# Moving the router product ahead of the state product, and the second norm behind the next image's score masks, in a fused retention and mixture-of-experts kernel

## The chip, the cores and the metric

The kernel runs on one core of one Trainium2 chip. The metric is device time in microseconds (us) of one execution; less is better. Five engines work side by side, each through its own instructions in order: PE (TensorE, matmuls), DVE (VectorE), ACT (ScalarE), POOL (GpSimd) and SP (SyncE, which here only issues DMAs). They wait for each other on semaphores.

## The reference

For each of 32 images: patches of a 3x224x224 picture are projected to 196 tokens of 256 numbers, position and bias are added, and 128 text tokens are appended (S = 324 tokens). Then come one retention block and one block of 8 experts, in which each expert chooses its 81 best tokens of each image.

```
h = concat(patches(x) @ W_embed + b + pos, txt)            # 32 x 324 x 256
n = layernorm(h)
q, k, v = per-head projections of n                         # 8 heads of 32
ret = groupnorm(((q k^T) * decay) v) * gn_w + gn_b          # causal, decay per head
g = n @ W1
h = h + (g * sigmoid(g) + ret) @ W2
n2 = layernorm(h)
probs = softmax(n2 @ gate_w^T)                              # 8 experts
g, m = top_k(probs over the 324 tokens, 81)                 # per image and expert
h = h + scatter_add(g * (gelu(n2[m] @ w1[e]) @ w2[e]))
```

## The kernel before

**Order of the work.** `plan()` writes one list of steps, and each engine walks through this list and issues its part of each step. The front part of the list (`attention_steps`) treats the images one after the other. Image i has the steps `("attn", i, p)`: p = 0 embed, 1 turn the normed rows, 2 project q, 3 the gated product and its tanh, 4 the state product (keys times values of the two picture chunks), 5 scores A, 6 scores B, 7 retain, 8 rows (and the squares and the group norm), 9 turn the normed rows, 10 the product with W2, 11 the split of the second norm's result in two f16 halves, 12 the router product of the *next* image. Steps 0 to 4 of image i+1 are woven into 8 to 12 of image i. Beside these stand `norm1` and `post` (the residual add), and `norm2`, the second layernorm of image i.

**The router in two parts.** The logits of an image are a "near" part (from the normed input, `route_near` on PE and `take_near` on DVE) and a "far" part (from the W2 product). Scores A wait for `c_near`, because scores overwrite PSUM bank 3 in which the near part stands.

**Groups.** The experts work on groups of images, of sizes 2, 4, 4, 4, 4, 4, 4, 4, 2. While group g goes through the retention block, the 8 experts of group g-1 run. `plan()` strews the expert steps (`gather`, `mm1` x 8, `mm2` x 4, `back` for each expert) between the front steps by the gaps in `GAP` and the costs in `COST`; `opens()` says at which front step the next eight experts may start. A "calm" group (1 to 6) spreads its top-k rounds (`choose`) over two images. `with_exponentials` puts the softmax's exponential (`exp`, on ACT) and its sum and division (`prob`, on DVE) of groups 2 to 7 behind the first later `mm1` step with f = 1, and at the latest straight ahead of `turnp`, the PE step that turns the probabilities and waits for `c_prob`.

**Buffers that make engines wait.** `mm1` step f writes PSUM bank f % 2, and may start when the gelu of f-2 (ACT, L1041) has read it. The gelu writes `h1f`, which has two pairs; it waits until the DVE has made the low half (L1418, `split`) of the pair before the last. `split` of an odd step f is held back (`owed`) until the DVE comes to the next `gather`, `mm1` or `mm2` step. `gather(e+1)` waits for the gelus of expert e's f = 0 and 1. `keep_clock` sends dummy matmuls (L809, up to the first expert window) by `WARM`.

At the start, ACT's queue carries W_embed, the small weights, W1 and W2; SP's carries image 0, text 0, position, bias and the decay constants.

## Time and profile before

| what | value |
|---|---|
| median of 3 runs | 1917.38 us (1915.35 to 1919.94) |
| the profiled execution, its own time | 1916.5 us |
| its span, first to last instruction | 1913.4 us |
| outside the span | 3.1 us |
| mean granted TensorE clock | 0.957 |
| busy, share of the span | PE 87%, DVE 70%, ACT 41%, POOL 40% |

The rows further down come from the profiled execution. A row of the timeline is one instruction, or several that follow each other closely on one engine. Its bracket says how long the engine had been idle before it, and whose result ended that.

### The profile page before, as it was taken

How to read it: one execution, taken by the hardware profiler on the slowest of the kernel's cores; microseconds unless marked ns; L12 is line 12 of the kernel's file. 1: busy time of each engine (PE TensorE's matmuls, PEld its weight loads, DVE VectorE, ACT ScalarE, POOL GpSimd, SP SyncE). 2: the span in 40 equal slices, each digit the busy share in tenths (PEclk: the TensorE clock that was granted, in tenths of full speed). 3: DMA queues.
4: the chain of work that ended last, by engine and by line, in shares of the span. 5: the costliest groups of instructions: out<-in, count | busy, mean ns of one | idle time of the engine just before them, and what ended most of it. 6: DMA issues, size and time to landing. Idle time of an engine off the chain costs nothing. (4 is left out here: it accounts for less than half of the span.)

```text
span 1913.4 us, 38597 instructions
## 1 busy us (share of the span) xinstructions
PE 1657.8 (87%) x15178; PEld 1284.4 (67%) x15178; DVE 1333.6 (70%) x3507; ACT 786.9 (41%) x1486; POOL 766.2 (40%) x598
## 2 busy tenths in 40 slices
PE   3876777668998899899998999989988999799887
PEld 2544666557776677677776777667767777566676
DVE  3778787896688777966687668866796567654332
ACT  0221343433443344434443444344444445255464
POOL 0100322125442464335432554246533553365364
PEclk9988888889999999999999999999999999899999
DMA  9975588648876798768874887589876875356575
GB/s 130 199 151 96 84 194 201 138 139 170 172 172 150 147 195 171 165 112 181 178 173 100 182 182 174 141 158 188 183 150 129 175 160 158 97 166 176 146 235 148
DMA packets 215469, 304.64 MB, mean 159 GB/s; under 512 B 60642, under 2 KB 189882, under 8 KB 196858
## 3 DMA queue, kind: packets, MB, share of 16 engines
q1 hardware_dynamic: 139186, 123.86, 37.7%
q10 hardware_dynamic: 20552, 135.65, 21.2%
q0 software_dynamic: 55552, 42.68, 14.1%
q8 instruction: 120, 1.97, 0.4%
q14 instruction: 59, 0.48, 0.1%
HBM read 242.52 MB, written 59.41 MB: 158 GB/s over the span
## 5 line engine op out<-in xcount | busy, mean ns | idle before, releaser
L902 PE MATMUL pf<-xin,wr 128*128 128x324 f16 (+1 forms) x3456 | 486.3, 289 | 66.4 <-ACT h1f L1041 61.2
L1574 POOL DMA_INDIRECT out_dram<-y,slout x200 | 354.9, 1775 | 414.9 <-ACT y L1069 266.8
L924 PE MATMUL pf<-h,wr 128*128 128x324 f16 (+1 forms) x3456 | 464.5, 292 | 0.0
L902 PEld LDWEIGHTS pf<-xin,wr 128*128 128x128 f16 x3456 | 311.7, 98 | 197.9 <-issue 58.4
L924 PEld LDWEIGHTS pf<-h,wr 128*128 128x128 f16 x3456 | 320.4, 100 | 112.7 <-issue 0.3
L1559 POOL DMA_INDIRECT xg<-x_split,idx x256 | 276.7, 1081 | 259.1 <-DVE idx L1390 170.9
L1041 ACT ACTIVATE h1f<-pf,wsc 128x324 f32<-128x324 f32 (+1 forms) x576 | 277.1, 497 | 236.0 <-PE pf L902 174.7
L1418 DVE SCALAR_TENSOR_TENSOR h<-h1f,wsc,h 128x648 f16<-128x648 f32 (+1 forms) x288 | 250.3, 879 | 150.6 <-ACT h L1049 148.0
L1058 ACT COPY yT<-pf 128x324 f32<-128x324 f32 (+1 forms) x144 | 56.9, 398 | 367.5 <-PE pf L924 367.5
L661 PE MATMUL pa<-we,xt 128*98 128x256 f32 x768 | 176.2, 387 | 0.0
L1049 ACT ACTIVATE h<-h1f,wsc 128x648 f16<-128x648 f32 (+1 forms) x216 | 167.4, 775 | 7.0
L661 PEld LDWEIGHTS pa<-we,xt 128*98 128x98 f32 x768 | 166.3, 245 | 2.4
L1209 DVE TENSOR_TENSOR sc<-pa,cst 98x784 f32<-98x784 f32 (+1 forms) x96 | 98.4, 1053 | 49.4 <-PE pa L745 49.4
L1069 ACT ACTIVATE y<-pf,gs 128x256 f32<-128x256 f32 (+1 forms) x200 | 79.1, 462 | 97.8 <-PE pf L935 97.8
L1264 DVE TENSOR_REDUCE ss<-sq 128x16 f32<-128x512 f32 x64 | 32.3, 546 | 121.9 <-ACT sq L1027 121.3
L1529 POOL TENSOR_SCALAR s<-s,undo,gn 128x324 f32<-128x324 f32 x64 | 43.7, 764 | 179.8 <-DVE s L1236 172.3
L785 PE MATMUL pa<-w2g,oT 128*128 128x264 f32 (+2 forms) x512 | 97.8, 346 | 14.9 <-DVE oT L1279 14.9
L1543 POOL TENSOR_TENSOR kt<-xh,cst 98x512 f32<-98x512 f32 x32 | 44.5, 1392 | 138.1 <-DVE xh L1135 115.6
L745 PE MATMUL pa<-qT,kT 32*98 32x98 f32 (+1 forms) x1536 | 60.2, 292 | 42.5 <-DVE near L1292 41.6
L785 PEld LDWEIGHTS pa<-w2g,oT 128*128 128x128 f32 x512 | 78.8, 198 | 24.6 <-DVE oT L1279 17.4
L745 PEld LDWEIGHTS pa<-qT,kT 32*98 32x98 f32 (+1 forms) x1536 | 48.5, 191 | 59.3 <-issue 53.5
L1534 POOL TENSOR_TENSOR xhl<-xs,xhl 128x768 f16<-128x768 f32 x32 | 66.8, 2086 | 42.7 <-ACT xhl L1034 32.8
(165 smaller groups left out, 2159.0 us busy)
## 6 DMA issues: line engine op xcount, KB each, us to landing
wr<-w_split ACTq DMA_DIRECT2D x128, 1024.0 KB, 6.6
xt<-in_x_dram SPq DMA_DIRECT2D x160, 196.0 KB
xt<-in_x_dram SPq DMA_DIRECT2D x96, 189.0 KB
w_split<-wr SPq DMA_DIRECT2D x16, 1024.0 KB, 5.0
raw<-in_L_ffn_w_dram SPq DMA_DIRECT2D x24, 512.0 KB, 8.6
xe<-in_x_dram SPq DMA_DIRECT2D x32, 196.0 KB
out_dram<-h SPq DMA_DIRECT2D x32, 196.0 KB
x_split<-xhl SPq DMA_DIRECT2D x32, 196.0 KB
```

The costliest lines, as they stand in the source:

```text
L661: last = pe.matmul(pa[0:HP, 0, D * c:D * (c + 1)], patches(xt, j, c), we[:, j, :], start=j == 0, stop=j == ES - 1)
L745: last = pe.matmul(pa[0:n, r, o:o + n], kT[a, hf, t0:t0 + n], qT[a, hf, t0:t0 + n], start=True, stop=True)
L785: last = pe.matmul(pa[:, bank, o:o + d1 - d0], oT[:, hf, t0:t0 + P], w2g[:, hf, d0:d1], start=hf == 0, stop=hf == DH - 1)
L902: last = pe.matmul(pf[:, m % 2, 0:n], wr[:, e % 2, 0, wp, o:o + P], xin[:, e % 2, hf, xp, 0:n], start=k == 0, stop=k == 5)
L924: last = pe.matmul(pf[:, 2 + dh, 0:n], wr[:, e % 2, 1, wp, o:o + P], hidden(e)[:, hp, f, :], start=k == 0, stop=k == 3 * FO - 1)
L1041: act.activation(h1f[:, m // 2 % 2, m % 2, 0:n], pf[:, m % 2, 0:n], ACT.Gelu, scale=wsc[:, e % NE, 0:1])\
L1049: act.activation(hidden(e)[:, 0, f - 1:f + 1, :], h1f[:, m // 2 % 2, :, 0:n], ACT.Copy, scale=wsc[:, e % NE, 1:2]).then_inc(c_hh, 1)
L1069: act.activation(y[0:n, e % 2, c, :], pf[0:n, bank, o:o + D], ACT.Copy, scale=gs[0:n, group_of(e) % 2, e % NE, c:c + 1]).then_inc(c_y, 1)
L1209: return dve.tensor_tensor(dst, src, m, ALU.mult)
L1418: dve.scalar_tensor_tensor(hidden(e)[:, 1, f - 1:f + 1, :], pair, scale, hi, ALU.mult, ALU.subtract)\
L1559: pool.indirect_dma_start(out=xg[0:CAP, e % 2, s, :], out_offset=None, in_=scr_x[g % 3][0:SIZES[g] * S], in_offset=bass.IndirectOffsetOnAx ...
L1574: pool.indirect_dma_start(out=out_rows, out_offset=bass.IndirectOffsetOnAxis(ap=slout[0:n, g % 2, e % NE, c:c + 1], axis=0), in_=y[0:n, e ...
```

## The change

Six things are edited.

1. `state(i)` writes PSUM bank 2 instead of bank 0, and so no longer waits for `c_s2` (the gated product read out of banks 0 and 1) but for `c_far` of the image before. Scores A take over the wait for `c_s2`.
2. `route_near(i)` and `take_near(i)` stand in step 4 of image i itself, ahead of the state product; before they were step 12 of image i-1.
3. `norm2(i-1)` and step 11 of i-1 stand behind step 7 of image i (behind the score masks, and behind the top-k rounds put there), but at the end of a group still behind step 4 of the next image, where they now follow the state product.
4. Steps 11 and 12 with gaps 1 and 2 become one gap of 3; 3 dummy matmuls before each step 12 go. `opens()` is set to step 4 of the image with s = 2 for a calm group.
5. W1 and W2 are loaded through SP's queue, behind image 0 and its text, not through ACT's.
6. Three waits around `turn_index` are moved to fit.

```
-GAP = {1: 1, 2: 5, 3: 3, 4: 4, 5: 3, 6: 5, 7: 4, 8: 3, 9: 5, 10: 3, 11: 1, 12: 2}
-WARM = {1: 3, 2: 10, 3: 4, 4: 7, 6: 7, 7: 5, 8: 3, 10: 9, 12: 3}
+GAP = {1: 1, 2: 5, 3: 3, 4: 4, 5: 3, 6: 5, 7: 4, 8: 3, 9: 5, 10: 3, 11: 3}
+WARM = {1: 3, 2: 10, 3: 4, 4: 7, 6: 7, 7: 5, 8: 3, 10: 9}
...
         choose(i, "mask")
+        if s:
+            put(0, ("norm2", i - 1))
+            put(0, ("attn", i - 1, 11))
         put(GAP[8], ("attn", i, 8), i, 8)
...
-        put(0, ("norm2", i), i, "norm2")
+        choose(i, "norm2")
         if more:
             put(GAP[4], ("attn", i + 1, 4), i, 4)
         elif g:
             choose(i, 4)
-        put(GAP[11], ("attn", i, 11))
+        if i + 1 == FIRST[g + 1]:
+            put(0, ("norm2", i))
+            put(0, ("attn", i, 11))
+        put(GAP[11], ("gap", i))
         if g and s == 0 and not calm(g - 1):
             put(0, ("index", g - 1))
-        put(GAP[12], ("attn", i, 12))
...
-    if step[0] != "attn" or GROUP[step[1]][0] == 0 or GROUP[step[1]][1] != 1:
+    if step[0] != "attn" or GROUP[step[1]][0] == 0:
         return step[0] == "rest"
-    return step[2] == (12 if calm(GROUP[step[1]][0] - 1) else 7)
+    g, s = GROUP[step[1]]
+    return (s, step[2]) == ((2, 4) if calm(g - 1) else (1, 7))
...
                 def state(i):
                     pe.wait_ge(c_kt, i + 1)
-                    pe.wait_ge(c_s2, i + 1)
+                    if i:
+                        pe.wait_ge(c_far, i)
...
-                            last = pe.matmul(pa[:, 0, o:o + P], kt[0:HP, c, P * hf:P * (hf + 1)],
+                            last = pe.matmul(pa[:, 2, o:o + P], kt[0:HP, c, P * hf:P * (hf + 1)],
...
                     elif p == 4:
+                        route_near(i)
                         state(i)
-                        if i == 0:
-                            route_near(0)
                     elif p == 5:
                         pe.wait_ge(c_state, 2 * i + 1)
+                        pe.wait_ge(c_s2, i + 1)
                         pe.wait_ge(c_near, i + 1)
...
                     elif p == 4:
+                        take_near(i)
                         dve.wait_ge(M_ST, i + 1)
```

**PE, between the gated product of image 14 and its scores A.** L725 (L736 in the changed file) is the gated product, L735 (L747) the state product, L800 (L812) the router product, L902 (L917) `mm1`, L935 (L950) `back`, L745 (L757) the scores. Before:

```order
L725 MATMUL pa<-xT,aw 128x324 x12
L902 MATMUL pf<-xin,wr 128x324 x12
L935 MATMUL pf<-cst,yT 128x128 x4
L935 MATMUL pf<-cst,yT 68x128 x2
L902 MATMUL pf<-xin,wr 128x324 x6
L735 MATMUL pa<-xh,kt 128x128 x4
L902 MATMUL pf<-xin,wr 128x324 x12
...
L800 MATMUL pa<-gate,xT 128x8 x2
L902 MATMUL pf<-xin,wr 128x324 x18
L745 MATMUL pa<-qT,kT 98x98 x16
```

After:

```order
L736 MATMUL pa<-xT,aw 128x324 x12
L917 MATMUL pf<-xin,wr 128x324 x18
...
L812 MATMUL pa<-gate,xT 128x8 x2
L747 MATMUL pa<-xh,kt 128x128 x4
L917 MATMUL pf<-xin,wr 128x324 x18
L897 MATMUL pf<-ident,xg 128x81 x16
L939 MATMUL pf<-h,wr 128x324 x12
L757 MATMUL pa<-qT,kT 98x98 x16
```

The router product now precedes the state product directly, and more expert work (one gather and one `mm2` step) lies between them and the scores.

**ACT, around the exponential of group 3, in image 14.** `lexp` is the exponential, L1058 (L1068) the copy of the experts' second product, L1022 (L1032) the copy behind retain, L1000 to L1002 (L1010 to L1012) three copies of picture columns, L1069 (L1079) the weighing of `back`. Before:

```order
L1049 ACTIVATE h<-h1f,wsc 128x648
L1086 ACT_TABLE_LOAD
L1086 ACTIVATE lexp<-ldif 128x96
L1058 COPY yT<-pf 128x324 x2
L967 DMA wr<-w_split 128x4096
L1022 COPY rT<-pa 128x648
L1000 COPY xt<-xt 32x196x2
L1001 COPY xt<-xt 32x196x2
L1002 COPY xt<-xe 32x196x2
L1041 ACT_TABLE_LOAD
L1041 ACTIVATE h1f<-pf,wsc 128x324 x2
```

After:

```order
L1032 COPY rT<-pa 128x648
L1010 COPY xt<-xt 32x196x2
L1011 COPY xt<-xt 32x196x2
L1012 COPY xt<-xe 32x196x2
L1096 ACT_TABLE_LOAD
L1096 ACTIVATE lexp<-ldif 128x96
L1079 ACTIVATE y<-pf,gs 128x256 x2
L1079 ACTIVATE y<-pf,gs 68x256
L1051 ACT_TABLE_LOAD
L1051 ACTIVATE h1f<-pf,wsc 128x324 x2
```

The exponential has moved behind retain of image 14. The same holds for groups 2 to 6 (images 10, 14, 18, 22 and 26); for group 7 it stays ahead of retain.

**DVE, behind the score masks of image 15.** L1219 are the masks, L1372 to L1375 a top-k round, L1123 to L1139 the inverse root, `xs` the second norm's result, L1424 a `split`, L1274 the sums of squares of the rows. After the change:

```order
L1219 TENSOR_TENSOR sc<-pa,cst 128x4x2x128
...
L1375 MATCH_REPLACE val<-top,val 32x331
L1123 TENSOR_SCALAR va<-mv 128x3
...
L1139 SCALAR_TENSOR_TENSOR rs<-rt,rs 128x3
L1329 TENSOR_TENSOR lg<-far,rs 128x24
L1145 TENSOR_SCALAR xs<-h,mv,rs 128x256 x3
L1424 SCALAR_TENSOR_TENSOR h<-h1f,wsc,h 128x648
L1274 TENSOR_REDUCE ss<-sq 128x16
```

Before, the rows from `va` to `xs` stood between the gated product's read-out and the state mask; the masks of image 15 were followed by three rounds and then at once by the sums of squares. In images without rounds, the norm follows the masks directly.

## Rows read from the trace of the kernel before

**Rows 1.** Windows: length, busy us of PE, PEld, DVE, ACT, POOL; PEclk, DMA, GB/s.

```profile
300.00:400.00 100.00, 67.88 (x641) 58.10 (x639) 86.81 (x225) 39.23 (x73) 24.55 (x19) 0.86 0.76 168
755.00:962.00 207.00, 194.34 (x1774) 150.73 (x1772) 151.99 (x403) 90.62 (x168) 96.73 (x74) 0.98 0.77 161
376.00:378.00 2.00, 1.77 (x4) 1.46 (x5) 1.69 (x11) 0.00 (x0) 0.00 (x0) 0.50 1.13 124
```

**Rows 2.** A wait of PE over the whole span: us in total, times, longest.

```profile
PE pa L745 <- DVE near L1292: 41.6, 14, 5.1
```

**Rows 3.** PE's waits from 755 to 962 us, one group of four images.

```profile
PE pf L902 <- ACT h1f L1041: 5.8, 5, 1.8
PE pa L745 <- DVE near L1292: 2.8, 1, 2.8
PE pa L868 <- DVE pack L1377: 2.2, 1, 2.2
PE pf L882 <- ACT h1f L1041: 1.1, 1, 1.1
PE pa L735 <- DVE s L1236: 0.7, 1, 0.7
```

**Rows 4.** Timeline, the exponential of group 3 and the turn of its probabilities.

```profile
756.75 1.28 ACT L1086 ACT_TABLE_LOAD   x1
758.99 2.36 DVE L1346 TENSOR_TENSOR prob<-lexp,lrec 128x96 f32<-128x96 f32 x1
766.55 0.46 PE L856 MATMUL pa<-cst,prob 98*32 98x98 f32 x3
768.78 1.28 ACT L1041 ACT_TABLE_LOAD   x1
```

**Rows 5.** The probabilities' product over the span: ns min/median/max.

```profile
L1346 DVE TENSOR_TENSOR prob<-lexp,lrec x9: 209/258/2362, 141.8 to 1713.5; 128x96 f32<-128x96 f32 x7, 128x48 f32<-128x48 f32 x2
```

**Rows 6.** Timeline of ACT, DVE and PE behind retain of image 16.

```profile
876.97 0.70 ACT L1022 COPY rT<-pa 128x648 f32<-128x648 f32 x1 [1.74 <-PE pa L760]
881.43 1.01 DVE L1264 TENSOR_REDUCE ss<-sq 128x16 f32<-128x512 f32 x2 [7.05 <-ACT sq L1027]
885.37 0.68 DVE L1217 TENSOR_TENSOR h<-pa,posb 98x512 f32<-98x512 f32 x1
885.72 3.70 PE L902 MATMUL pf<-xin,wr 128*128 128x324 f16 x24
885.92 1.19 ACT L1069 ACTIVATE y<-pf,gs 128x256 f32<-128x256 f32 x3 [4.25 <-PE pf L935]
887.43 0.86 DVE L1418 SCALAR_TENSOR_TENSOR h<-h1f,wsc,h 128x648 f16<-128x648 f32 x1
910.91 0.81 ACT L1034 CAST xhl<-xs 128x768 f16<-128x768 f32 x1
```

**Rows 7.** Timeline, first and last of the second norm's instructions, image 16.

```profile
906.32 0.16 DVE L1113 TENSOR_SCALAR va<-mv 128x3 f32<-128x3 f32 x1
908.88 1.06 DVE L1135 TENSOR_SCALAR xs<-h,mv,rs 128x256 f32<-128x256 f32 x3
```

**Rows 8.** Timeline, the near product and POOL's subtraction in image 15.

```profile
806.36 3.10 DVE L1292 TENSOR_TENSOR near<-near,std 128x24 f32<-128x24 f32 x1
807.08 2.33 POOL L1534 TENSOR_TENSOR xhl<-xs,xhl 128x768 f16<-128x768 f32 x1
```

**Rows 9.** Timeline, top-k rounds behind the masks of image 15, and retain's copy.

```profile
818.00 0.48 DVE L1364 MAX8 top<-val 32x8 f32<-32x331 f32 x1
819.58 0.49 DVE L1364 MAX8 top<-val 32x8 f32<-32x331 f32 x1
822.41 0.70 ACT L1022 COPY rT<-pa 128x648 f32<-128x648 f32 x1 [1.74 <-PE pa L760]
```

**Rows 10.** Timeline, scores A of image 1.

```profile
94.67 1.66 PE L745 MATMUL pa<-qT,kT 32*98 32x98 f32 x32 [4.17 <-DVE near L1292]
```

**Rows 11.** Timeline, DVE at the end of the first embed.

```profile
34.92 0.69 DVE L1217 TENSOR_TENSOR h<-pa,posb 98x512 f32<-98x512 f32 x1 [3.23 <-issue]
```

More of the change, by code:

```diff
@@ L597, in _ @@
                 load_text(0)
+                for m in range(DH):
+                    sp.dma_start(aw32[:, RG + m, :, :], W1.rearrange("(h p) d -> p h d", h=DH)[:, :, P * m:P * (m + 1)])\
+                        .then_inc(d_mats, 16)
+                for hf in range(DH):
+                    sp.dma_start(w2g[:, hf, 0:D], W2[P * hf:P * (hf + 1), :]).then_inc(d_mats, 16)
                 sp.dma_start(posb[0:HP, :, :], pos[0].rearrange("(c p) d -> p c d", c=2)).then_inc(d_pos, 16)
@@ L828, in attention @@
                     elif p == 4:
+                        route_near(i)
                         state(i)
-                        if i == 0:
-                            route_near(0)
                     elif p == 5:
                         pe.wait_ge(c_state, 2 * i + 1)
+                        pe.wait_ge(c_s2, i + 1)
                         pe.wait_ge(c_near, i + 1)
+                        g, s = GROUP[i]
+                        if g and s == 1 and not calm(g - 1):
+                            pe.wait_ge(c_idx, g)
                         scores(0, 0)
@@ L848, in attention @@
                         mix(i)
-                    elif p == 12 and i + 1 < B:
-                        route_near(i + 1)
                 def turn_choice(g):
@@ L864, in turn_index @@
                         pe.wait_ge(c_rn, 2 * FIRST[g + 1] + 4)
+                    elif g + 1 < NG:
+                        pe.wait_ge(c_near, FIRST[g + 1] + 2)
                     else:
-                        pe.wait_ge(c_far, min(FIRST[g + 1] + 1, B))
+                        pe.wait_ge(c_far, B)
                     n = NE * SIZES[g]
@@ L988, in load_attention_weights @@
                             act.dma_start(aw32[a, k, :, a], w.rearrange("(h r) d e -> r d h e", h=DH)[r]).then_inc(d_weights, 16)
-                    for m in range(DH):
-                        act.dma_start(aw32[:, RG + m, :, :], W1.rearrange("(h p) d -> p h d", h=DH)[:, :, P * m:P * (m + 1)])\
-                            .then_inc(d_mats, 16)
-                    for hf in range(DH):
-                        act.dma_start(w2g[:, hf, 0:D], W2[P * hf:P * (hf + 1), :]).then_inc(d_mats, 16)
                 def take_left(i):
@@ L1238, in attention @@
                     elif p == 4:
+                        take_near(i)
                         dve.wait_ge(M_ST, i + 1)
                         dve.tensor_tensor(sbd[:, :, :, :].rearrange("p h u e -> p (h u) e"),
-                                          pa[:, 0, :].rearrange("p (k e) -> p k e", k=4),
+                                          pa[:, 2, :].rearrange("p (k e) -> p k e", k=4),
                                           bd.unsqueeze(1).broadcast_to([P, 4, P]), ALU.mult).then_inc(c_state, 1)
@@ L1251, in attention @@
                                 .then_inc(c_w2G, 1)
-                            take_near(0)
                     elif p == 5:
@@ L1281, in attention @@
                         last.then_inc(c_oT, 1)
-                    elif p == 12 and i + 1 < B:
-                        take_near(i + 1)
                 def take_near(i):
@@ L1384, in index @@
                         dve.wait_ge(M_RT, FIRST[g + 1] + 2)
-                    elif g + 1 < NG:
-                        dve.wait_ge(M_NEAR, FIRST[g + 1] + 2)
                     if g >= 2:
```

## Prediction

> **What bounds the kernel now.** I read the windows first: from 755 to 962 us, one steady group of four images, PE is busy 194.3 of 207.0 us, DVE 152.0 and ACT 90.6 [rows 1]. So PE sets the time there, and only what makes it stand still counts. Between 300 and 400 us, where the expert weights are prepared as well, DVE is busy 86.8 of 100 us and PE 67.9: DVE sets the time [rows 1]. Then the waits of PE. Over the span it stood 41.6 us in 14 waits for the near part of the router [rows 2]. In the steady group its waits add up to 12.6 us: 5.8 for gelus in five pieces (one of 1.8, one of 1.5, three of 0.8), 2.8 for the near part, 2.2 for the choice (`pack`), 1.1 for gelus before a gather, 0.7 for the gated product's read-out [rows 3]. Last the timeline around these waits. The near product itself lasted 3.10 us, to 809.46, while POOL's subtraction of step 11 ran to 809.41 [rows 8]: the second norm right before it had set that subtraction off.
>
> I count "steady groups" as those whose exponential comes late after the change: groups 2 to 6, in images 10, 14, 18, 22 and 26, that is five, about 1,035 us. Times behind retain are written R + t, R being the end of retain.
>
> **1. What is removed (steady part).** The near part and the state no longer stand behind the second norm and the subtraction it sets off, the state no longer waits for the read-out, two steps instead of none lie between `mm1` 7 of a group's last expert and the next gather, and the hi half of step 11 leaves the run of `mm1` ahead of scores A: 2.8 + 0.7 + 1.1 + 0.8 = 5.4 us per group [rows 3], times 5: **-27 us**. This is nearly certain. After the change the near product follows the gated read-out, when POOL is at its 1.2 us of gated work; should it be held up, scores A still lie three `mm1`, a gather and an `mm2` step behind.
>
> **2. The exponential (steady part).** This is an effect that the change's words don't name. The expert steps fall otherwise between the front steps, and the first `mm1` with f = 1 behind `soft` now comes after `turnp`. So the exponential is put right ahead of `turnp`, behind retain and ACT's copies. PE cannot pass `turnp` until the probabilities are there, and everything of PE is queued behind it: `back`, `mm1`, rows, embed. Today the turn follows retain at once, at 766.55, and the probabilities had been ready five microseconds before. In the new order: ACT's copies end at R + 2.2 (768.78 against 766.55); the table load takes 1.28, to R + 3.5; the probabilities' product starts 0.96 behind the end of the load (758.03 to 758.99), at R + 4.45 [rows 4]; it takes 0.26 [rows 5], so the turn starts at R + 4.7. PE stands 4.7 us, five times: **+23.5 us**. Bounds: 4.2 and 7 each (the 2.36 us of one product [rows 5]).
>
> By the table load's row, the exponential followed with no gap. The Trainium skill (ScalarE: Activation LUTs, What ACT_TABLE_LOAD costs) states about 1.38 us of drain beside 1.28 us of load for each switch of sets. With it the wait would be 6.1 us and the sum 7 us higher. The trace does not show it.
>
> **3. The rest of these images (s = 0).** The three rounds of top-k start only when the turned values are there: copied at R + 5.7, rounds of 1.58 [rows 9] to R + 10.4, a held-back split 0.9, the row sums and group norm 3.94 (881.43 to 885.37), one more round 1.58, then 2.06 until the next split and 0.86 for it [rows 6]: R + 19.8, and a gelu 0.5 behind it. PE needs 8.8 for `back`, two `mm1`, rows and embed (876.91 to 885.72 holds the same pieces) and 3.5 for four `mm1` [rows 6]: R + 4.7 + 0.3 + 12.3 = R + 17.3. Today a gather does not follow; now `gather` stands there and wants the gelu of the step two before: 3.0 us of waiting, and 0.4 for the product with W2 behind it. Today's 1.5 us goes [rows 3]. +1.9, five times: **+9.5**, bounds 0 and +15.
>
> **4. Images with s = 1.** Behind the masks DVE has three rounds, then the second norm, and ACT's step 11 stands in front of `back`, the gelus and the squares. The rounds start 4.3 before R (818.00 against 822.35) and end at R + 0.45 [rows 9]. The norm takes 3.6 with POOL busy beside it [rows 7], 3.1 here: R + 3.55. ACT then does the hi half 0.81, the weighing 1.19 [rows 6], two gelus, a copy and the squares: sums at R + 7.9, group norm done R + 11.9, the last round and the pack R + 13.85. PE, done with embed at R + 8.9, waits for the pack 4.9 us. After a wait of this length the clock falls: in a window behind one it was 0.50 of full speed, the lower of its two levels (1.2 against 2.4 GHz) [rows 1], and the scores took 1.66 us [rows 10]; I add 1.4. (In part 3 the same is hidden in the next wait.) Against 2.2 for the pack and 1.8 for the gelu today [rows 3]: +2.3, five times: **+11.5**, bounds -5 and +17.
>
> **5. Images with s = 2 and 3, ten of them.** DVE idles 7.05 us before the row sums [rows 6]; the norm fits into that and costs nothing by itself. But ACT gets hi half and weighing in front of the squares, 0.81 + 1.19: the sums start at R + 4.5 + 2.0 = R + 6.5 instead of R + 4.5, the next image's residual input at R + 10.45, and the split of steps f = 4 and 5, which is held back behind both, ends at R + 13.4; the gelu that needs its buffer is done at R + 13.9 [rows 6]. PE comes to the gather at R + 8.8 + 3.5 = R + 12.3: 1.6 us of waiting, and 0.5 at the W2 product, whose input stands behind three splits. Against 0.8 today: +1.3, ten times: **+13**. Below: 0 each, if the squares are not late. Above: 2.2 each.
>
> **6. Images 0 to 9.** PE's near waits sum to 41.6 less 14 in the steady part, so some 27 us [rows 2]. But DVE sets the time here, and its work is the same. In image 1 scores A would start 4.2 us earlier [rows 10], but then the norm of 3 us stands in the way of the row sums, where DVE has nearly no idle time. Worked through, images 0 to 3 win 0.7, 0.3, 1.4 and 1.2; for the other six I take the better half of what they could, some 7. **-11**, bounds -22 and +4.
>
> **7. The end and the start.** Images 30 and 31, whose exponential is not late: +1.3 each as in part 5, less 0.7 for the read-out: **+2**, bounds -4 and +6. W1 and W2 move behind image 0 in another queue; the bytes are the same. DVE stood idle 3.2 us at the end of the first embed [rows 11], so that much delay of W1, W2, position and bias is hidden: **0**, bounds -1 and +1.5; without that cover each microsecond would count. Nine dummy matmuls less: they stood in waits, 0.
>
> **Sum**: -27 + 23.5 + 9.5 + 11.5 + 13 - 11 + 2 = +21.5. The profiled execution took 1916.5 us, 0.9 below the median of the runs; that gives 1938, and 1939 against the median.
>
> **The rivals.** (a) *The norm is hidden and nothing grows late behind it*: faster. Its place is the DVE's idle time behind the masks. For it: 7.05 us idle, 41% ACT load. Against it: ACT and DVE go in order, and a gather now follows the run of four `mm1`. Parts 3, 4 and 5 then give 0 to 3 together instead of 34: 1905. It decides when their sum falls under 12 us, 0.6 us for each of 20 images. (b) *Nothing measurable*: half of part 5, part 6 at -18: 1915 to 1920. (c) *Cold clock and a busy DVE*: each wait over 4 us costs its 1.4 to 1.9 us of slow matmuls unhidden, and images 0 to 9 give back nothing: +9 + 11, 1959. (d) *The exponential is not late* (what the change's words say): parts 2 and 3 fall away, 1906. Against it stands the written order of ACT; I give it next to nothing.
>
> The Trainium skill (SBUF — State Buffer, SBUF: two separate sides) states that DVE and GpSimd share a port pair as an exclusive lock, for DVE instructions with two SBUF inputs too. The trace agrees [rows 8]. By that rule the moved subtraction (2.33 us) could stop the group norm's chain of small products, where it stopped the near product before. By my times it runs from R + 4.4 to R + 6.7 with s = 1, ahead of the chain at R + 7.9. Should it land on it, part 4 grows by up to 11 us: this is within (c).
>
> **Chances.** Forecast (1922 to 1950) 0.52, (c) and above 1950 0.17, (b) 0.09, (a) with (d) 0.22. A measurement of this kernel tells 0.2%, 3.8 us, from no change. Faster by more 0.21, within 0.07, slower by more 0.72. The range leaves out one tenth on each side: 1903 to 1959; the forecast's own is 1922 to 1950.
>
> **What would show it.** The turn of the probabilities waits 4 to 6 us in images 10, 14, 18, 22 and 26, with the probabilities as releaser: part 2. Scores A wait for neither near part nor state: part 1. Gathers wait for gelus once per image, 1 to 3 us: parts 3 and 5. The pack wait grows to 4 or 5 us: part 4. PE busy between 300 and 400 us above 70: part 6. The sum is wrong above all if the squares are not late, or if the first 400 us gain all of their waits.

## The result, and the profile after

The changed kernel took 1991.13 us (median of 4 runs, 1987.57 to 1992.89) against 1917.81 us of the kernel before, measured beside it (4 runs, 1915.35 to 1919.94). The ratio is 1.038, with a 95% interval of 1.036 to 1.0401: 73 us slower. The forecast was 1938 us with a range of 1903 to 1959. So the direction was right, and the size was missed by 53 us; the measured time lies 32 us above the range.

In the profiled execution the span grew from 1913.4 to 1987.8 us, by 74.4. First the page's busy times of the changed kernel.

```profile
PE 1693.2 (85%) x15169; PEld 1304.5 (66%) x15169; DVE 1306.7 (66%) x3507; ACT 787.1 (40%) x1486; POOL 769.5 (39%) x598
```

The same row of the kernel before has 1657.8 us for PE. The number of matmuls is nearly the same (nine dummy matmuls fewer), yet they took 35.4 us more. So only 39.0 of the 74.4 us are standing still; the rest is in the main the same work at a lower clock (0.937 on average, 0.957 before). PE's busy time also differs between executions of the same work: 1657.8 us in the kernel before, 1664.3 in the one that differs from it only in the queue of two loads (the last but one of the experiments). Two windows, to be held against [rows 1] (length, busy us of PE, PEld, DVE, ACT, POOL; PEclk, DMA, GB/s):

```profile
300.00:400.00 100.00, 69.49 (x588) 60.32 (x588) 83.77 (x227) 37.50 (x68) 22.21 (x18) 0.78 0.76 161
800.00:1022.00 222.00, 201.23 (x1772) 153.63 (x1772) 148.21 (x402) 90.66 (x167) 93.88 (x72) 0.95 0.74 151
```

The steady group takes 222 us instead of 207. PE is busy 6.9 us longer in it, and its mean clock is 0.95 instead of 0.98. VectorE has less work than before (148.2 against 152.0), and the time still grew: it is not the bound here. PE's waits in that group, to be held against [rows 3]:

```profile
PE pf L897 <- ACT h1f L1051: 5.7, 6, 1.7
PE pf L917 <- ACT h1f L1051: 5.1, 1, 5.1
PE pa L869 <- DVE prob L1354: 4.7, 1, 4.7
PE pa L883 <- DVE pack L1385: 4.7, 1, 4.7
PE pa L797 <- DVE oT L1289: 0.6, 2, 0.5
```

They sum to 20.8 us instead of 12.6. The waits for the near part and for the read-out are gone (part 1). The probabilities (part 2), the pack (part 4) and the gathers (parts 3 and 5) stand where the forecast put them. The second row, one wait of 5.1 us in `mm1` for the gelu, stands nowhere in the forecast.

The timeline shows two of these waits, the turn of the probabilities in image 14 and the pack in image 15 (start, duration; in brackets the idle time and its releaser):

```profile
797.43 1.28 ACT L1096 ACT_TABLE_LOAD   x1
798.73 0.28 ACT L1096 ACTIVATE lexp<-ldif 128x96 f32<-128x96 f32 x1
799.66 0.26 DVE L1354 TENSOR_TENSOR prob<-lexp,lrec 128x96 f32<-128x96 f32 x1
799.97 0.72 PE L869 MATMUL pa<-cst,prob 98*32 98x98 f32 x3 [4.70 <-DVE prob L1354]
...
866.02 0.34 PE L883 MATMUL pa<-cst,pack 32*81 32x32 f32 x1 [4.69 <-DVE pack L1385]
```

The exponential followed the table load after 0.02 us, so the drain of 1.38 us that the Trainium skill states (ScalarE: Activation LUTs, What ACT_TABLE_LOAD costs) does not show here either: 4.70 us is what the row gave, 6.1 what the page would have given.

Now the wait that was missed, at the end of each group. This is the timeline around it in image 17 (VectorE, ScalarE, POOL and PE; rows between are left out):

```profile
995.67 0.21 DVE L1300 TENSOR_TENSOR near<-near,std 128x24 f32<-128x24 f32 x1
995.80 0.68 DVE L1252 TENSOR_TENSOR sbd<-pa,cst 128x512 f32<-128x512 f32 x1
...
996.86 0.16 DVE L1123 TENSOR_SCALAR va<-mv 128x3 f32<-128x3 f32 x1
...
999.44 1.05 DVE L1145 TENSOR_SCALAR xs<-h,mv,rs 128x256 f32<-128x256 f32 x3
1000.52 0.83 ACT L1044 CAST xhl<-xs 128x768 f16<-128x768 f32 x1 [5.65 <-DVE xs L1145]
...
1001.26 0.95 ACT L1051 ACTIVATE h1f<-pf,wsc 128x324 f32<-128x324 f32 x2
...
1001.84 1.74 PE L917 MATMUL pf<-xin,wr 128*128 128x324 f16 x6 [5.06 <-ACT h1f L1051]
```

The softmax behind a group's last image needs that image's norm, so there it is not moved behind the masks: norm and step 11 are written right behind step 4 (the last lines of the loop in the diff). ScalarE is handed the cast at once, and stands 5.65 us until VectorE has made the norm (996.86 to 1000.49). The gelus of the `mm1` that PE has just done are queued behind that cast, and PE's next `mm1` needs their buffer: it stands 5.06 us. This happens at the end of five groups, at 557.94, 779.50, 1001.84, 1220.52 and 1442.27 us, and with 7.36 us at the end of group 1, at 339.43.

A wait of the same kind stands at another place, behind the score masks of image 7. There VectorE comes to the moved norm only behind a split and three rounds of top-k, and ScalarE's cast waits for it:

```profile
414.22 0.15 DVE L1123 TENSOR_SCALAR va<-mv 128x3 f32<-128x3 f32 x1
417.16 0.83 ACT L1044 CAST xhl<-xs 128x768 f16<-128x768 f32 x1 [4.99 <-DVE xs L1145]
418.35 0.99 PE L917 MATMUL pf<-xin,wr 128*128 128x162 f16 x6 [7.36 <-ACT h1f L1051]
```

The near product itself took 0.21 us, against 3.10 before [rows 8]: the subtraction no longer holds it up.

The clock was lost behind such waits, in these windows of two microseconds (same columns):

```profile
976.00:978.00 2.00, 2.00 (x9) 1.13 (x8) 1.86 (x8) 0.00 (x0) 0.00 (x0) 0.50 1.04 322
1002.00:1004.00 2.00, 2.00 (x14) 1.30 (x12) 1.96 (x2) 0.59 (x2) 1.08 (x1) 0.50 0.80 328
1088.00:1090.00 2.00, 2.00 (x9) 1.15 (x9) 1.68 (x7) 0.14 (x1) 0.00 (x0) 0.50 0.07 15
1022.00:1024.00 2.00, 1.95 (x11) 1.66 (x12) 1.39 (x4) 0.24 (x1) 0.00 (x0) 0.61 0.05 12
```

Each follows a wait: 1.7 us of a gather, 5.1 of `mm1`, 4.7 of the pack, 4.7 of the probabilities. In the first three PE is fully busy at 0.50, the lower of its two levels; in the last it is busy 1.95 of 2.00 us, at 0.61 on average.

The start of the turn of the probabilities marks each group, and so dates the loss:

| turn of group | before | after | after less before |
|---|---|---|---|
| 0 | 149.30 | 146.36 | -2.9 |
| 1 | 359.84 | 357.97 | -1.9 |
| 2 | 560.99 | 578.15 | +17.2 |
| 3 | 766.55 | 799.97 | +33.4 |
| 4 | 973.43 | 1022.05 | +48.6 |
| 5 | 1179.32 | 1240.64 | +61.3 |
| 6 | 1386.55 | 1462.45 | +75.9 |
| 7 | 1608.93 | 1690.24 | +81.3 |

Against the kernel before nothing is lost up to 358 us; then each group loses 13 to 19 us up to group 6's turn.

### The profile page after: what moved, and what is told of

It is laid out like the page before. It is cut to its first block and busy times, and to the rows that moved or that the text cites. A ratio compares the mean times of both kernels' runs of the same rounds, so it can differ in the third digit from the quotient of the medians.

```text
span 1987.8 us, 38578 instructions
## 1 busy us (share of the span) xinstructions
PE 1693.2 (85%) x15169; PEld 1304.5 (66%) x15169; DVE 1306.7 (66%) x3507; ACT 787.1 (40%) x1486; POOL 769.5 (39%) x598
## 5 line engine op out<-in xcount | busy, mean ns | idle before, releaser
L917 PE MATMUL pf<-xin,wr 128*128 128x324 f16 (+1 forms) x3456 | 504.9, 298 | 80.7 <-ACT h1f L1051 71.5
L1580 POOL DMA_INDIRECT out_dram<-y,slout x200 | 344.9, 1725 | 382.0 <-ACT y L1079 309.6
L917 PEld LDWEIGHTS pf<-xin,wr 128*128 128x128 f16 x3456 | 323.9, 101 | 223.6 <-ACT h1f L1051 72.7
L1424 DVE SCALAR_TENSOR_TENSOR h<-h1f,wsc,h 128x648 f16<-128x648 f32 (+1 forms) x288 | 238.5, 832 | 155.1 <-ACT h L1059 152.0
L1068 ACT COPY yT<-pf 128x324 f32<-128x324 f32 (+1 forms) x144 | 57.1, 398 | 317.2 <-PE pf L939 317.2
L1219 DVE TENSOR_TENSOR sc<-pa,cst 98x784 f32<-98x784 f32 (+1 forms) x96 | 98.5, 1054 | 86.8 <-PE pa L757 86.8
L1549 POOL TENSOR_TENSOR kt<-xh,cst 98x512 f32<-98x512 f32 x32 | 35.8, 1120 | 290.7 <-DVE xh L1145 276.5
L1540 POOL TENSOR_TENSOR xhl<-xs,xhl 128x768 f16<-128x768 f32 x32 | 53.7, 1679 | 212.8 <-ACT xhl L1044 198.0
L897 PE MATMUL pf<-ident,xg 81*128 81x81 f16 x1024 | 65.2, 212 | 45.6 <-ACT h1f L1051 38.6
L797 PEld LDWEIGHTS pa<-w2g,oT 128*128 128x128 f32 x512 | 81.3, 204 | 33.3 <-DVE oT L1289 25.1
L1535 POOL TENSOR_SCALAR s<-s,undo,gn 128x324 f32<-128x324 f32 x64 | 73.5, 1493 | 68.2 <-DVE s L1246 59.8
L1019 ACT ACTIVATE xT<-pa 128x648 f16<-128x648 f32 x32 | 22.7, 708 | 190.0 <-PE pa L680 189.8
L897 PEld LDWEIGHTS pf<-ident,xg 81*128 81x128 f16 x1024 | 51.8, 105 | 65.7 <-issue 40.5
L1274 DVE TENSOR_REDUCE ss<-sq 128x16 f32<-128x512 f32 x64 | 32.3, 546 | 94.4 <-ACT sq L1037 94.1
```

Of the source, the lines that this page charges most:

```text
L797: last = pe.matmul(pa[:, bank, o:o + d1 - d0], oT[:, hf, t0:t0 + P], w2g[:, hf, d0:d1], start=hf == 0, stop=hf == DH - 1)
L897: last = pe.transpose(turned[:, hf, part, s, 0:CAP], xg[0:CAP, e % 2, s, o:o + P], ident16[0:CAP, 0:CAP])
L917: last = pe.matmul(pf[:, m % 2, 0:n], wr[:, e % 2, 0, wp, o:o + P], xin[:, e % 2, hf, xp, 0:n], start=k == 0, stop=k == 5)
L1219: return dve.tensor_tensor(dst, src, m, ALU.mult)
L1424: dve.scalar_tensor_tensor(hidden(e)[:, 1, f - 1:f + 1, :], pair, scale, hi, ALU.mult, ALU.subtract)\
L1535: last = pool.tensor_scalar(s2b[:, hf, :], s2[:, hf, :], unw, gn[:, 1, hf:hf + 1], ALU.mult, ALU.add)
```

## The experiments

Twelve kernels in three batches. Each ratio is against the kernel before, run beside it (medians 1920.25, 1919.43 and 1917.49 us in the three batches). "Changed kernel" is the one of the diff, 1991 us.

**The exponential put back.** The changed kernel with one condition wider:

```
-        elif owed is not None and not ready and step[0] == "mm1" and step[2] == 1:
+        elif owed is not None and not ready and step[0] in ("mm1", "gather") and step[2] == 1:
```

> The changed kernel (1991 us), with the exponential and the probabilities of a calm group put behind the next gather instead of straight ahead of the turn. Theory A (each late piece costs its wait and then some 2 us of slow clock): five waits of 4.7 us and five times 2 us go, 33 us: 1958. Theory B (PE is held up by the new order of the expert steps anyway, and the wait only moves to the next step): less than 12 us gained, above 1979.

Measured: 1956.25 us (1954.88 to 1957.81), ratio 1.0193 [1.0156, 1.023]. The wait of 4.70 is gone, and PE's busy time fell from 1693.2 to 1675.0 us. So the late exponential cost 35 us: five waits of 4.7, and some 18 us of slow matmuls, less what came back (the next gather now waits 2.9 us instead of 1.3, five times).

**Step 11 of a group's last image behind the free place.**

```
         if i + 1 == FIRST[g + 1]:
             put(0, ("norm2", i))
-            put(0, ("attn", i, 11))
         put(GAP[11], ("gap", i))
+        if i + 1 == FIRST[g + 1]:
+            put(0, ("attn", i, 11))
```

> The changed kernel, with step 11 (ACT's hi half, POOL's and the store's part) of each group's last image moved behind the gap of 3, the second norm itself left where it is. Theory A (ACT stands in front of the gelu, waiting for the norm's result): the five waits of 5.1 us before mm1 and their slow clock go, 7 us each, 35 us: 1956. Theory B (the norm on DVE delays the splits, and the gelu waits for them): less than 12 us gained, above 1979.

Measured: 1950.25 us (1946.18 to 1952.22), ratio 1.0156 [1.0117, 1.0194]. The five waits of 5.1 in `mm1` are gone, one of 2.31 for the masks came in their place in each group, and PE's busy time is 1667.8. The wait that was missed cost 41 us with its clock. That ScalarE's cast stood in its queue ahead of its input is shown as the cause: the norm stayed where it was, and only step 11 moved. Step 11 has POOL's subtraction in it too, but that started at 1001.44, after ScalarE was already at the gelus (1001.26), so it was not what held PE up.

**The second norm back at its old place**, all else as changed. Only the lines of the steps are edited:

```
-        if s:
-            put(0, ("norm2", i - 1))
-            put(0, ("attn", i - 1, 11))
...
-        choose(i, "norm2")
+        put(0, ("norm2", i), i, "norm2")
...
-        if i + 1 == FIRST[g + 1]:
-            put(0, ("norm2", i))
-            put(0, ("attn", i, 11))
+        put(0, ("attn", i, 11))
         put(GAP[11], ("gap", i))
```

> The changed kernel with only the second norm and step 11 put back to where they were before (norm ahead of step 4, step 11 behind it); the exponential stays late. Theory A (the norm's and step 11's new places cost the mm1 wait of 5.1, most of the gathers' 1.7 and half of the pack's growth): some 11 us in each of five periods and a few in the others, 60 us: 1930, with the exponential's 33 us still in it. Theory B (the new order of the expert steps costs the gathers' and the pack's waits whatever the norm does): 35 us, 1956.

Measured: 2006.54 us (2005.26 to 2007.31), ratio 1.0453 [1.0416, 1.049]. Both theories missed: with the norm back the kernel is 15 us slower still. So the norm's new place is a gain in this order too, and the loss is somewhere else. In a group of it (797 to 1022 us) the probabilities still wait 4.7 us, the pack waits 2.6 instead of 4.7 and the gathers of images with s = 2 and 3 wait 0.9 instead of 1.7, but `mm1` waits 4.6, 2.2 and 2.1 us for gelus.

**Only the near part, the state and the loads changed.** The same, with step 11, the free places and the opening of the experts as in the kernel before:

```
-GAP = {1: 1, 2: 5, 3: 3, 4: 4, 5: 3, 6: 5, 7: 4, 8: 3, 9: 5, 10: 3, 11: 3}
+GAP = {1: 1, 2: 5, 3: 3, 4: 4, 5: 3, 6: 5, 7: 4, 8: 3, 9: 5, 10: 3, 11: 1, 12: 2}
...
-        put(0, ("attn", i, 11))
-        put(GAP[11], ("gap", i))
+        put(GAP[11], ("attn", i, 11))
         if g and s == 0 and not calm(g - 1):
             put(0, ("index", g - 1))
+        put(GAP[12], ("gap", i))
...
-    if step[0] != "attn" or GROUP[step[1]][0] == 0:
+    if step[0] not in ("attn", "gap") or GROUP[step[1]][0] == 0 or GROUP[step[1]][1] != 1:
         return step[0] == "rest"
-    g, s = GROUP[step[1]]
-    return (s, step[2]) == ((2, 4) if calm(g - 1) else (1, 7))
+    if calm(GROUP[step[1]][0] - 1):
+        return step[0] == "gap"
+    return step[0] == "attn" and step[2] == 7
```

> The kernel before with its list of steps unchanged, but the router product and its read-out ahead of the state product in step 4, the state in bank 2 and W1 and W2 in the other queue; step 12 is empty. Theory A (the near wait of 41.6 us came from the near part standing behind POOL's subtraction and the state mask): 2.8 + 0.7 us in each of five periods and half of the 37 us of the first images go: 1917 - 17 - 18 = 1882. Theory B (the near part still stands behind the second norm, and DVE sets the time in the first images): only the steady part is gained, 1900 to 1908.

The nine dummy matmuls of step 12 are left out here too. Measured: 1905.18 us (1896.9 to 1910.65), ratio 0.9908 [0.9874, 0.9942]: faster than the kernel before by 1%. Its profiled execution is its slowest, 1910.65 us. Steady groups gain nothing in it: the one from 757.98 to 966.20 us takes 208.2 us, in the kernel before 206.9 (766.55 to 973.40). The waits for the near part and for the read-out are gone from the group; these two are new, and the gelus in `mm1` wait 7.2 us instead of 5.8:

```profile
PE pa L763 <- DVE sc L1215: 2.3, 1, 2.3
PE pa L753 <- DVE sc L1215: 0.7, 1, 0.7
```

What this execution gains stands at the start: the first turn of the probabilities is at 143.22 us instead of 149.30.

Between this kernel and the last there are 101 us, and what differs are `opens`, how the free places are split and one expert step ahead of step 11. From here on the suspect is the opening: it decides where the 3 units of free place fall, and with that how many expert steps stand between any two front steps.

**Both single edits at once** (the first two).

> Both single edits in one kernel: the exponential behind the first gather or first product of the next expert, and step 11 of a group's last image behind the free steps instead of in front of them. Theory A (the two losses lie at different places and each brings its own cold stretch of TensorE, so they add): 1991 - 35 - 41 = 1915 us (1908 to 1922), the waits of 4.7 before the turn of the probabilities and of 5.1 in the first product both gone, PE's busy time near 1650. Theory B (PE is only handed on to the next late release, the pack or the next gather, and what one edit gives back the other has given back already): 1935 to 1950, with longer waits on the pack or in the gathers than 4.7 and 1.7.

Measured: 1930.61 us (1928.76 to 1933.47), ratio 1.0059 [1.0039, 1.0079], 15 us above theory A and 4 below theory B. No wait grew, so theory B is wrong in its cause. The page says where the 15 us are:

```profile
PE 1667.6 (87%) x15169; PEld 1289.1 (67%) x15169; DVE 1305.7 (68%) x3507; ACT 787.7 (41%) x1486; POOL 772.0 (40%) x598
```

PE's busy time fell by 25.6 us from the changed kernel's, not by the 18.2 + 25.4 of the single edits. What it stood still (span less busy) fell by 35.2, more than the 15.8 + 13.6 of the two. So the idle time of both came back in full, and the busy time did not: 18 us of what the two gave back one by one are missing, nearly three times the 6.5 us by which busy time differed for the same work. It is the clock that doesn't add over the two edits; in which matmuls was not looked at.

**And step 11 of the other images behind step 8.**

```
         if s:
             put(0, ("norm2", i - 1))
-            put(0, ("attn", i - 1, 11))
         put(GAP[8], ("attn", i, 8), i, 8)
+        if s:
+            put(0, ("attn", i - 1, 11))
```

> As the kernel with both edits, and for the second to last image of each group step 11 (ScalarE's cast of the new tokens and what follows) stands behind step 8 instead of in front of it; the second norm stays behind the masks. Theory A (the waits of 4.7 on the pack and of 1.7 in the gathers come from ScalarE's cast, which waits for VectorE's norm and holds up the gelus queued behind it): the gathers' waits fall under 0.7, the pack's under 3, 20 to 30 us less than the kernel with both edits, 1885 to 1895. Theory B (these waits come from VectorE's norm itself, which stands in front of the release of the pack and of the gelu's partner): within 5 us of the kernel with both edits, same waits.

Measured: 1964.91 us (1962.1 to 1966.7), ratio 1.0233 [1.0205, 1.0262]: 34 us slower than without it. Both theories missed. The gathers' waits grew from 1.7 to 3.9 us, and the timeline in image 20 shows why:

```profile
1118.14 0.18 DVE L1133 SCALAR_TENSOR_TENSOR rt<-rt 128x24 f32<-128x24 f32 x1
1118.36 3.15 DVE L1135 SCALAR_TENSOR_TENSOR rg<-rt,rg 128x24 f32<-128x24 f32 x1
1119.14 2.32 POOL L1542 TENSOR_TENSOR xhl<-xs,xhl 128x768 f16<-128x768 f32 x1
...
1126.82 0.46 PE L899 MATMUL pf<-ident,xg 81*128 81x81 f16 x8 [3.89 <-ACT h1f L1053]
```

One small product of the group norm, 0.18 us otherwise, took 3.15 and ended at 1121.51, right behind POOL's subtraction (1121.46). In this kernel 18 such products on 128x24 took over 1 us, 53 us together; in the kernel with both edits none did, in the changed kernel two, 3.1 us together. By the rule named ahead of the result (the Trainium skill, SBUF — State Buffer, SBUF: two separate sides), the two engines share a pair of ports that only one of them holds at a time; the trace agrees. Step 11 behind step 8 drops POOL's work onto the chain on which the next gelus depend. In the changed kernel it ended ahead of the chain, as the forecast had it.

**The norm moved at the old numbers of expert steps.** The kernel "only the near part, the state and the loads", plus:

```
+        if s:
+            put(0, ("norm2", i - 1))
+            put(0, ("attn", i - 1, 11))
         put(GAP[8], ("attn", i, 8), i, 8)
...
-        put(0, ("norm2", i), i, "norm2")
+        if i + 1 == FIRST[g + 1]:
+            put(0, ("norm2", i), i, "norm2")
+        else:
+            choose(i, "norm2")
...
-        put(GAP[11], ("attn", i, 11))
+        put(GAP[11], ("attn", i, 11) if i + 1 == FIRST[g + 1] else ("space", i))
```

> Near part first, state in bank 2, W1 and W2 in the other queue, and the numbers of expert steps between the attention steps as in the kernel before; only the second norm and step 11 of images that are not a group's last move behind the next image's masks. It differs from the kernel with the near part first (1905 us) by that move alone. Theory A (the move trades the waits of 1.1 to 1.9 in the first products, five per steady group, for 1.7 in three gathers and 2.5 more on the pack, one for the other): 1900 to 1912, no mark against 1905. Theory B (the place of the norm is the cause of most of what the whole change lost): 1930 or more. Theory C (the move is a gain, and only the new numbers of expert steps spoil it): 1880 to 1892.

Measured: 1884.81 us (1883.04 to 1886.1), ratio 0.9816 [0.979, 0.9843]. Theory C: the norm's move is worth 20 us, and this kernel, which has both moves of the title but not the new opening, nor norm and step 11 of a group's last image together behind step 4, is the fastest of all. A steady group of it, and PE's waits in it:

```profile
747.48:952.44 204.96, 193.56 (x1776) 150.30 (x1773) 149.63 (x402) 90.46 (x167) 95.71 (x73) 0.98 0.78 164
```

```profile
PE pf L919 <- ACT h1f L1053: 6.9, 6, 1.8
PE pa L885 <- DVE pack L1387: 4.0, 1, 4.0
PE pf L899 <- ACT h1f L1053: 0.3, 1, 0.3
```

The pack still waits 4.0 us, but no gather waits over 0.3 and no probability is late. PE's busy time in a group (193.6) and its clock (0.98) are those of the kernel before [rows 1].

**The same, with step 11 behind step 8.** The edit is that of the kernel before the last.

> As the kernel in which only the norm and step 11 moved at the old numbers of expert steps, with step 11 of those images behind step 8. Theory A (ScalarE's cast in front of the gelus is what costs at the new place): 15 to 25 us less than that kernel, gathers' waits under 0.7. Theory B (VectorE's norm is what costs there): within 5 us of it.

Measured: 1891.06 us (1888.81 to 1892.81), ratio 0.9848 [0.9821, 0.9875], 6 us slower than without it. Theory A is wrong; theory B's 5 us are just passed, on the slow side.

**The opening put back, alone.** The changed kernel with the place where a group's experts open as before:

```
-    if step[0] != "attn" or GROUP[step[1]][0] == 0:
+    if step[0] not in ("attn", "gap") or GROUP[step[1]][0] == 0:
         return step[0] == "rest"
     g, s = GROUP[step[1]]
-    return (s, step[2]) == ((2, 4) if calm(g - 1) else (1, 7))
+    return s == 1 and (step[0] == "gap" if calm(g - 1) else step[0] == "attn" and step[2] == 7)
```

> The changed kernel with one line put back: where the next group of experts opens. In the change it is step 4 of the image with s = 2; here it is the free place at the end of the image with s = 1, where step 12 stood before. That alone gives back the numbers of expert steps between the attention steps that the kernel before had (2, 5, 3, 1, 3, 1, 4, ... instead of 3, 5, 2, 1, 2, 3, 3, ...) and the early exponential. Theory A (the loss of the whole change comes from this line, through which the first product, the gather and the exponential come to stand in other places): 1880 to 1900 us, no wait of 4.7 before the turn of the probabilities; the wait of 5.1 at a group's end shorter or gone. Theory B (the exponential is all it does): 1956, as with the exponential's edit alone, the 5.1 at a group's end still there.

Measured: 1912.73 us (1907.8 to 1922.32, 10 runs), ratio 0.9963 [0.9938, 0.9987]. The opening's place is worth 78 us, more than the whole loss; the time is 13 us above theory A's range. It counts from the start: the turn of group 1 is at 348.97 us, 9.0 ahead of the changed kernel's. The exponential is early again, PE's busy time is 1660.5, and the wait at a group's end is down to 3.7:

```profile
1163.51 0.16 DVE L1123 TENSOR_SCALAR va<-mv 128x3 f32<-128x3 f32 x1
1165.38 1.05 DVE L1145 TENSOR_SCALAR xs<-h,mv,rs 128x256 f32<-128x256 f32 x3
1166.47 0.83 ACT L1044 CAST xhl<-xs 128x768 f16<-128x768 f32 x1 [3.89 <-DVE xs L1145]
...
1167.79 1.67 PE L917 MATMUL pf<-xin,wr 128*128 128x324 f16 x6 [3.72 <-ACT h1f L1051]
```

This kernel differs from the fastest one (above, 1885) only at a group's last image, where norm and step 11 stand together behind step 4 instead of around it with an expert step between, and in how the free place is split. The 28 us between them are that; in the list of the change these are the end of item 3 and the first half of item 4.

**The opening moved, alone**, in the fastest kernel. The same line, the other way:

```
-    if step[0] not in ("attn", "gap") or GROUP[step[1]][0] == 0 or GROUP[step[1]][1] != 1:
+    if step[0] != "attn" or GROUP[step[1]][0] == 0:
         return step[0] == "rest"
-    if calm(GROUP[step[1]][0] - 1):
-        return step[0] == "gap"
-    return step[0] == "attn" and step[2] == 7
+    g, s = GROUP[step[1]]
+    return (s, step[2]) == ((2, 4) if calm(g - 1) else (1, 7))
```

> The fastest kernel so far (1885 us: near part first, norm behind the masks, old numbers of expert steps) with only the opening of the next group's experts moved to where the change has it. Theory A (that line carries the loss): 1930 or more, with the late exponential's 4.7 back (23.5 of it), gathers' waits of 1.7 instead of the 1.1 to 1.9 of the first product, and PE's clock lower. Theory B (the exponential alone): 1885 + 35 = 1920.

Measured: 1967.51 us (1963.94 to 1970.58), ratio 1.0259 [1.0213, 1.0304]: 83 us more for the opening. Theory A. PE's waits in one group:

```profile
PE pf L898 <- ACT h1f L1052: 6.0, 6, 1.7
PE pa L870 <- DVE prob L1355: 4.7, 1, 4.7
PE pa L884 <- DVE pack L1386: 4.7, 1, 4.7
PE pf L918 <- ACT h1f L1052: 2.1, 1, 2.1
```

The probabilities' 4.7 and the gathers' 1.7 are back, and PE's busy time is 1683.2 us against 1652.9. The group, from 1003.91 to 1222.26 us, is 13 us longer than the one of the fastest kernel above. 5.9 of these are PE's busy time (199.5 against 193.6 us), 7.5 its waits. The turn of group 1 comes 9.0 us later (354.43 against 345.42). And this kernel is 24 us faster than the changed one (1968 against 1991), from which it differs as the fastest kernel does from the one with the opening put back: at a group's last image and in the split of the free place.

**The loads alone.** The kernel before with W1 and W2 in the other queue, as in the last piece of the diff.

> The kernel before with W1 and W2 loaded in the other queue behind the first image, nothing else. Theory A (hidden, as the prediction has it: the wait for Wk at the start stays at 23.3 and the first products wait 0.6 or less longer): no mark against before, 1915 to 1921. Theory B (the first images gain from it, as the changed kernel is 3 us ahead at the first turn of the probabilities): 1912 to 1916, the first turn at 146 to 147 instead of 149.3.

Measured: 1919.29 us (1914.63 to 1929.2, 10 runs), ratio 1.0019 [0.9997, 1.0042]: nothing, as theory A has it. Wk is waited for 23.30 us, and the first turn starts at 149.34.

**The norm alone.** The kernel before with the three edits of the norm's move shown above.

> The kernel before with only the second norm and step 11 of images that are not a group's last moved behind the next image's masks; the near part stays in its old place behind step 11's old place, the state in its old bank. Theory A (the norm's move is worth 20 us, as it was on top of the near part's move, 1905 to 1885): 1895 to 1902. Theory B (the gain needs the near part ahead of the state: here its read-out is no longer behind the norm's work and the wait of 2.8 for it goes with either edit, so that each alone brings most of it): 1885 to 1892. Theory C (nothing alone): 1915 to 1922.

Measured: 1896.93 us (1889.44 to 1900.46), ratio 0.9884 [0.9833, 0.9934]: 20 us, theory A. The near part is still at step 12, but the norm no longer stands ahead of it, and no near wait of 0.4 us or more is left in a steady group (964 to 1168 us). The group from 762.43 to 964.40 us takes 202.0 us; the gelus in `mm1` wait less, the pack longer than the 2.2 us of before:

```profile
PE pf L908 <- ACT h1f L1047: 4.2, 3, 1.9
PE pa L874 <- DVE pack L1383: 4.0, 1, 4.0
```

## Why the prediction was wrong

By its own steps; the sums are of the profiled executions.

**Part 1** (-5.4 per group) has the waits right and what they are worth wrong: none of the four is left in that form, but moving the near part and the state alone took nothing off the steady part, as other waits came in their place. From the turn of group 1 to that of group 7 the kernel before takes 1249 us, the kernel with only the near part, the state and the loads changed 1252, and the one with the norm alone 1235: the norm's move shortens the groups by itself, and removes the near wait too. **Part 2** (4.7 us, five times) held: 4.69 to 4.70 were measured, and the drain that would have made it 6.1 did not come. **Part 4** gave 4.9 us for the pack, and 4.7 were measured; the gelu's wait went as said. **Part 5** gave 1.6 for each gather and 0.5 behind it, and 1.71 and 0.47 were measured. By the kernel with the norm back 2.1 us of the pack's wait and 0.8 of each gather's come with the norm's place; the gathers wait the other 0.9 without it. What the two parts leave out is that this place saves more than it costs: 15 us in the new order, 20 in the old one. **Part 3** was too high: the gather behind the late exponential waits 1.29 to 1.44 us and the product behind it 0.47, not 3.0 and 0.4. **Part 7's** start is 0 (the loads alone, 1.0019 [0.9997, 1.0042]); the end gave back 6.9 us where +2 was forecast (after the turn of group 7: +81.3 falls to +74.4).

**The step that failed** is the working of parts 3 to 5 as a whole: it went through the images with s = 0, s = 1 and s = 2, 3 by what stands behind their retain, and stopped there. The end of the group was not worked through, although the diff has lines for it alone: a second norm and step 11 right behind step 4, with no expert step between them. That is 5.06 us of wait per group. Taken away by step 11 alone, it is worth 41 us with what follows from it; the old written order at this place, with the old split of the free place, is worth 24 us (1968 against 1991) and 28 us (1885 against 1913).

**The second miss is the clock.** The forecast added 1.4 us per group, for the pack, and took the rest as hidden in the next wait. PE's busy time per group grew by 6.9. For one steady group the account closes: forecast +6.1; missed wait +5.1; clock 5.5 more than forecast; part 3 less by 1.6; together 15.1, and 15.0 were measured (222 against 207).

**The third is part 6.** It gave -11 for images 0 to 9. Images 0 to 5 gained 1.9 us (the turn of group 1). Images 6 to 9 then lost: at the turn of group 2 the changed kernel is 17.2 us behind, 12.5 without the exponential's 4.7. PE's waits in that stretch, 358 to 578 us:

```profile
PE pf L917 <- ACT h1f L1051: 14.4, 6, 7.4
PE pa L797 <- DVE oT L1289: 7.1, 4, 5.1
PE pf L897 <- DMA xg<-x_split,idx: 6.4, 2, 3.8
PE pf L897 <- ACT h1f L1051: 5.6, 4, 2.2
```

12.4 of the 14.4 us are the wait of 7.4 behind the masks of image 7, which is the norm's new place, and that of 5.1 at the end of the group. The gathers wait 6.4 us for their rows by DMA, which no step of the forecast had. With the opening put back these same images take 202.3 us instead of 220.2 (turns at 348.97 and 551.27 us), and the waits for DMA are 3.3. So here too most of it is the new spacing of the expert steps; the wait in image 7 is not (6.9 us with the opening put back). That kernel is 10.9 us ahead of the kernel before at the turn of group 1 and 9.7 at the turn of group 2, close to the -11 of part 6: the forecast had no term for what the opening does here. The forecast took VectorE for the bound in images 0 to 9, but between these turns PE was busy 175.8 of 220.2 us and VectorE 154.4: what held in the first 360 us held no longer.

In this kernel's own sum the three misses close the account: part 6 by 23.5 us (+12.5 instead of -11), the steady groups by 38.3 (+68.8 from there to the turn of group 7 instead of +30.5), the end by -8.9; together 52.9, and 74.4 less 21.5 is 52.9.

**The rivals.** The measured time is nearest to (c), the cold clock, which had 1959 us. But it lies 32 us above that too. Its mechanism is there but is less than half of the loss (35.4 of 74.4 us). That the first turn is only 2.9 us ahead speaks for its other half. Rival (a), the norm hidden, did not come about in the changed kernel, yet it is right of the norm's move by itself: 20 us faster in the old order. Rival (b), nothing measurable, did not happen. Rival (d), the exponential not late, was given next to nothing and did not happen.

**What the loss came from, by experiment.** The two moves of the title are no loss: the near part and the state ahead, with the loads, are worth 12 to 15 us (1905 against 1920, and 1885 against 1897), the norm behind the masks 20 us (each of two pairs), the loads nothing. The loss came with two edits beside them. The larger is the place where the experts open, the last sentence of item 4: 78, 83 and 101 us in three pairs of kernels (1913 to 1991, 1885 to 1968, 1905 to 2007; the last with the free places and the place of step 11 changed too). The smaller is the group's last image with the new split of the free place: 24 and 28 us, with the experts opening late and as before. 1920 less 15 and 20, plus 83 and 24, is 1992; 1991 were measured.

The opening made the exponential late and put a gather where PE had an `mm1`. It lengthened the wait for the cast at a group's end only from 3.7 to 5.1 us; that wait itself comes with the group's last image. How the 7.5 us of waits and 5.9 us of busy time that the opening costs in a steady group divide beyond the exponential's 4.7 was not taken apart further. Most of the gathers' waits of 1.7 take the place of waits of 1.1 to 1.9 in `mm1`, and that the busy time is the clock behind them is shown only by subtraction.

## What to carry to other kernels

Where free places in a written order are shared out by a budget, one line that shifts where the budget opens moves every step behind it; test it alone before judging the edits beside it. A wait that an edit removes is a gain only if nothing takes its place: the near part's wait went, and the group took as long as before. Work through every kind of place that the order has, the last image of a group too, and look for an instruction queued in an in-order engine ahead of its input: what stands behind it is late, not the instruction itself. Count a wait on TensorE with the slow matmuls behind it, and don't add such losses: the two edits gave back 18.2 and 25.4 us of busy time one by one, and 25.6 together.

## What the runs showed of the hardware that was not expected

- Waits of 1.7 us were enough to be followed by matmuls at 0.50: the gather at 973.7 us, then 976 to 978 us at 0.50. In the fastest kernel a wait of 1.87 us was followed by twelve matmuls in 3.00 us, and one of 1.85 by the same twelve in 1.82. The length of the last wait alone does not decide it.
- A 0.18 us instruction of VectorE on 128x24 took 3.15 us beside POOL's subtraction of 2.32 us, and total VectorE time of that kernel grew by 45.9 us (1351.6 against 1305.7) with no work added.
- The exponential starts 0.02 us behind its table load (798.71 to 798.73).
